# Lifts of the first group on three engines, and a group's gate products spread over four steps

### Which function is being tuned?

```python
x_norm = layer_norm(x, in_gamma, in_beta)
thought = x_norm[:, -1, :] @ agg_w + agg_b
for _ in range(K_STEPS):                      # 4 steps
    t = layer_norm(thought, pn_gamma, pn_beta)
    t = gelu(t @ d1_w + d1_b)                 # 512 -> 2048
    thought = thought + (t @ d2_w + d2_b)     # 2048 -> 512
broadcast = (thought @ bc_w + bc_b)[:, None, :]
gate = sigmoid(x @ gate_w + gate_b)           # x is (16, 100, 512)
out = x + gate * broadcast
return layer_norm(out, out_gamma, out_beta)   # after a layer norm of x ahead of it all
```

### Which lines change?

Group 3's turned rows get memory of their own (`x2c`). The 96 gate products of the groups 2 and 3 become one list: 14, 16, 10 and 12 of them stand in the four steps (before 19, 29, 10 and 12) and 44 behind the last step (before 26). Group 3's four turns are spread over the steps 2 and 3. The four lifts of the first group, all ScalarE's before, go to VectorE (0 and 3), ScalarE (1) and GpSimd (2), and the additions of 1 to the gates move behind.

```diff
--- before.py
+++ after.py
@@ -161,6 +161,8 @@
         heat = nc.alloc_sbuf_tensor_at("heat", [P, D], BF16, offset=at_t, align_bytes=32)
 
         x2a_h, x2a_l = parts_at([("x2a_h", GL), ("x2a_l", GL)], at_w)
+        x2c_h, = parts_at([("x2c_h", GL)], at_kv + 2 * KD * D * 4)
+        x2c_l, = parts_at([("x2c_l", GL)], at_o)
         att_h, att_l = parts_at([("att_h", GL), ("att_l", GL)], at_a)
 
         ctx_h, ctx_l = [None] * 2, [None] * 2
@@ -276,6 +278,7 @@
              "hid_ready", "down_done"))
         bc_done, bc_ready = sem("bc_done"), sem("bc_ready")
 
+        first_lifted = [sem(f"first_lifted{b}") for b in range(GB)]
         (lifted, back_done, o_ready, o_minus_ready, o_squares_ready, o_var_ready, o_rstd_ready,
          o_scaled, x_biased, out_ready, gate_raised) = (sem(n) for n in (
              "lifted", "back_done", "o_ready", "o_minus_ready", "o_squares_ready", "o_var_ready",
@@ -311,11 +314,11 @@
         def x2_parts(s):
 
 
-            return ((x2a_h, x2a_l), (x_h, x_l))[s] if s < 2 else (att_h, att_l)
+            return ((x2a_h, x2a_l), (x_h, x_l), (att_h, att_l), (x2c_h, x2c_l))[s]
 
         def x2_bank(s, b):
 
-            return ps_tr if s < 2 or b % 2 == 0 else ps_mm[1]
+            return ps_tr if s != 2 or b % 2 == 0 else ps_mm[1]
 
         def gates_of(g, s):
 
@@ -348,6 +351,11 @@
                     body(g, s)
             for s in range(GB):
                 body(NG - 1, s)
+
+        def lift_operands(s):
+
+
+            return (gates_of(0, s), bc_half[:, :, s].unsqueeze(2).to_broadcast([P, KD, L]))
 
         passed = {n: sem(f"{n}_passed") for n in ("pe", "act", "dve", "pool")}
 
@@ -655,7 +663,7 @@
 
             def turn_x2(s, b):
 
-                if s < 2:
+                if s != 2:
                     if s or b:
                         pe.wait_ge(tr2_used, GB * s + b)
                 elif b == 1:
@@ -853,11 +861,13 @@
 
 
             parts_of_gate = 3 * KD
-            later = {2: 19, 3: 10}
-
-            def gate_products(n, first, count):
+            whole = KD * parts_of_gate
+
+            def gate_products(first, count):
+
 
                 for i in range(first, first + count):
+                    n, i = 2 + i // whole, i % whole
                     m, j = divmod(i, parts_of_gate)
                     if j == 0:
                         pe.wait_ge(kept["fg"], KD * n + m - 1)
@@ -912,9 +922,10 @@
                 turn_thought(s + 1)
                 if half == 0:
                     turn_x2(n, 0)
-                    turn_x2(n, 1)
+                    if n == 2:
+                        turn_x2(n, 1)
                 else:
-                    gate_products(n, later[n], 4)
+                    gate_products(14 + 26 * (s // 2), 4)
 
                 pe.wait_ge(tht_ready, s + 2)
                 for k in range(KD):
@@ -923,19 +934,21 @@
                                        start=(k == 0), stop=(k == KD - 1))
                 mm.then_inc(up_done, 1)
                 if half == 0:
-                    turn_x2(n, 2)
+                    turn_x2(n, 2 if n == 2 else 1)
                 else:
-                    gate_products(n, later[n] + 4, 2)
+                    if n == 3:
+                        turn_x2(n, 3)
+                    gate_products(18 + 26 * (s // 2), 2)
                 for h in range(2):
                     pe.wait_ge(up_kept, 2 * s + h + 1)
                     for i in range(2):
                         t = pe.transpose(hid_bank[h][:, i * P:(i + 1) * P],
                                          hid[:, (2 * h + i) * P:(2 * h + i + 1) * P], ident[:, :])
                     t.then_inc(upt_done, 1)
-                if half == 0:
+                if s == 0:
                     turn_x2(n, 3)
-                else:
-                    gate_products(n, later[n] + 6, 3)
+                elif half:
+                    gate_products(20 + 26 * (s // 2), 3)
 
                 pe.wait_ge(w_loaded["d2"], 32)
                 carry_in(s + 1)
@@ -948,20 +961,21 @@
                                            start=False, stop=(n8 == 15))
                 mm.then_inc(down_done, 1)
                 if s == STEPS - 1:
-                    gate_products(3, 19, 3)
+                    gate_products(49, 3)
                     return
                 if half == 0:
-                    gate_products(n, 0, 4)
+                    if n == 3:
+                        turn_x2(n, 2)
+                    gate_products(30 * (s // 2), 4)
                     spread_mean(s + 2)
-                    gate_products(n, 4, 3)
+                    gate_products(30 * (s // 2) + 4, 3)
                     spread_var(s + 2)
-                    gate_products(n, 7, later[n] - 7)
+                    gate_products(30 * (s // 2) + 7, 7 if s == 0 else 3)
                 else:
-                    gate_products(n, 28, 4)
+                    gate_products(23, 4)
                     spread_mean(s + 2)
-                    gate_products(n, 32, 3)
+                    gate_products(27, 3)
                     spread_var(s + 2)
-                    gate_products(n, 35, 13)
 
 
             bank_use.update({0: ("fg", KD - 1), 1: ("fg", KD)})
@@ -989,20 +1003,23 @@
 
             pe.wait_ge(th_ready, 1)
             pe.transpose(ps_pt[:, 1, 0:P], thought, ident[:, :]).then_inc(tht_done, 1)
-            gate_products(3, 22, 4)
+            gate_products(52, 8)
             pe.wait_ge(w_loaded["bc"], 16)
             pe.wait_ge(tht_ready, STEPS + 2)
             in_strips(ps_s[:, 0, :], [(th_t[:, k, :], bc[:, k, :]) for k in range(KD)]).then_inc(up_done, 1)
 
-            gate_products(3, 26, 3)
+            gate_products(60, 4)
             pe.wait_ge(up_kept, 2 * STEPS + 1)
             pe.transpose(ps_pv[:, 0:P], hid[:, 0:P], ident[:, :]).then_inc(bc_done, 1)
-            gate_products(3, 29, 9)
+            gate_products(64, 8)
 
             def back(g, s):
 
                 i = GB * g + s
-                pe.wait_ge(lifted, i + 1)
+                if is_first(g):
+                    pe.wait_ge(first_lifted[s], 1)
+                else:
+                    pe.wait_ge(lifted, i - GB + 1)
                 if is_first(g):
                     if s >= 2:
                         pe.wait_ge(kept["fg"], KD * NG + s - 3)
@@ -1011,8 +1028,8 @@
                 for k in range(KD):
                     t = pe.transpose(back_bank[s][0:L, k * P:(k + 1) * P], lift[:, s, k, :], ident[:, :])
                 t.then_inc(back_done, 1)
-                if is_first(g) and s == 0:
-                    gate_products(3, 38, 10)
+                if is_first(g) and s < 3:
+                    gate_products(72 + 6 * s, 12 if s == 2 else 6)
 
             each_out(pe, back)
 
@@ -1328,12 +1345,17 @@
                 act.activation(warm[:, 1:2], ones[:, 0:1], ACT.Gelu).then_inc(warmed, 1)
                 if half == 0:
                     keep_x2(n, 0)
-                    keep_x2(n, 1)
+                    if n == 2:
+                        keep_x2(n, 1)
                 act.wait_ge(up_done, s + 1)
                 for h in range(2):
                     cols = slice(h * D // 2, (h + 1) * D // 2)
                     act.activation(hid[:, cols], ps_s[:, 0, cols], ACT.Copy).then_inc(up_kept, 1)
-                if half == 0:
+                if s:
+                    keep = {2: 1, 3: 3}.get(s)
+                    if keep:
+                        keep_x2(3, keep)
+                else:
                     keep_x2(n, 2)
                 for h in range(2):
                     act.wait_ge(z_ready, 2 * s + h + 1)
@@ -1341,17 +1363,15 @@
                                    z_t[:, h * 8 * B:(h + 1) * 8 * B].rearrange("p (f b) -> p f b", b=B), ACT.Gelu
                                    ).then_inc(hid_ready, 1)
                 if half == 0:
-                    keep_x2(n, 3)
-                    keep_gate(n, 0)
-                else:
-                    for m in range(1, KD if n == 2 else 2):
-                        keep_gate(n, m)
+                    keep_x2(n, 3 if n == 2 else 2)
+                keep_gate(2, s)
 
             for s in range(STEPS):
                 think(s)
 
             act.wait_ge(up_done, STEPS + 1)
             act.activation(hid[:, 0:P], ps_s[:, 0, 0:P], ACT.Copy).then_inc(up_kept, 1)
+            keep_gate(NG - 1, 0)
 
             def raise_gate(g, s):
 
@@ -1361,12 +1381,12 @@
                 for k in range(KD):
                     row = bc_half[:, k, bass.ds(i, 1)]
                     c = act.activation(lift[:, s, k, :], gates_of(g, s)[:, k, :], ACT.Copy, scale=row)
-                c.then_inc(lifted, 1)
+                c.then_inc(first_lifted[s] if is_first(g) else lifted, 1)
 
             def measure_out(g, s):
 
                 i = GB * g + s
-                if not (isinstance(g, int) and i >= NG * GB - 2):
+                if not (isinstance(g, int) and (i < 2 or i >= NG * GB - 2)):
                     raise_gate(g + (s + 2) // GB, (s + 2) % GB)
```

(38 more changed lines are left out.)

### What does the profiler show before the change?

One profiled execution on the slowest core, in us unless ns is written; L12 is line 12 of the kernel. 1 busy time (PEld: TensorE's weight loads), 2 busy tenths in 40 slices (PEclk: granted clock), 3 DMA queues, 4 the chain that ended last, 5 costly groups with the idle time before them and its releaser, 6 DMA issues.

```text
span 395.7 us, 8827 instructions
## 1 busy us (share of the span) xinstructions
PE 350.0 (88%) x3431; PEld 287.2 (73%) x3432; DVE 258.3 (65%) x526; ACT 178.8 (45%) x384; POOL 117.1 (30%) x125
## 2 busy tenths in 40 slices
PE   1999989999999999999999999889999999993541
PEld 0587877799789789888779988789976677582320
DVE  1767889407899353989552988957147444138996
ACT  1285654541654431366451266741232222149892
POOL 1310534071434030243311242622000100017784
PEclk9999999999999999999999999999999999997555
DMA  7964040000020000010000003073790000101333
GB/s 222 333 180 112 6 182 2 0 2 2 0 76 2 2 1 0 0 44 31 0 0 2 0 2 108 2 301 127 269 383 4 2 2 2 43 2 43 89 98 104
DMA packets 7173, 27.48 MB, mean 69 GB/s; under 512 B 1286, under 2 KB 1670, under 8 KB 5598
## 3 DMA queue, kind: packets, MB, share of 16 engines
q1 hardware_dynamic: 7134, 26.96, 20.2%
HBM read 23.65 MB, written 3.28 MB: 68 GB/s over the span
## 4 chain that ended last, share of the span: by engine, by line
PE 52%; DVE 16%; ACT 12%; issue 11%; POOL 4%; DMA 2%; SPq 1%; DVEq 0%; ACTq 0%; POOLq 0%
PE ps_mm L494 29%; PE ps_mm L866 5%; PE ps_heads L947 4%; PE ps_heads L628 3%; PE ps_heads L922 3%; DVE kv_arena L1537 3%; DVE probs_t L1535 3%; DVE probs_t L1545 2%; ACT kv_arena L1129 2%; ACT kv_arena L1086 2%; PE ps_pv L642 2%; ACT kv_arena L1120 2%; DVE kv_arena L1899 2%; ACT c_arena L1363 2%; PE ps_heads L614 1%
## 5 line engine op out<-in xcount | busy, mean ns | idle before, releaser
L1968 POOL TENSOR_TENSOR kv_arena<-kv_arena,probs_t 100x720 f32<-100x720 f32 x32 | 45.6, 1427 | 76.8 <-DVE probs_t L1550 75.6
L1120 ACT ACTIVATE kv_arena<-kv_arena 100x720 f32<-100x720 f32 x32 | 25.6, 801 | 62.1 <-DVE kv_arena L1537 62.1
L494 PE MATMUL ps_mm<-c_arena,wkv_arena 128*128 128x360 f32 x128 | 43.9, 482 | 0.0
L1936 POOL TENSOR_TENSOR ctx_l<-c_arena,ctx_h 128x384 fp32r<-128x384 f32 (+5 forms) x24 | 16.0, 695 | 56.2 <-ACT ctx_h L1097 56.2
L494 PEld LDWEIGHTS ps_mm<-c_arena,wkv_arena 128*128 128x128 f32 x128 | 23.2, 194 | 12.0 <-issue 2.4
L1545 DVE TENSOR_REDUCE probs_t<-kv_arena 100x8 f32<-100x720 f32 x32 | 28.7, 897 | 4.0 <-ACT kv_arena L1120 4.0
L1535 DVE TENSOR_REDUCE probs_t<-ps_heads 100x8 f32<-100x720 f32 x32 | 28.9, 902 | 3.7 <-PE ps_heads L614 3.6
L1056 ACT ACTIVATE t_arena<-ps_mm,half_gate_b 128x400 f32<-128x400 f32 x16 | 9.5, 593 | 45.8 <-PE ps_mm L866 26.7
L1537 DVE TENSOR_TENSOR kv_arena<-ps_heads,probs_t 100x720 f32<-100x720 f32 x32 | 29.1, 908 | 1.1
L1558 DVE SCALAR_TENSOR_TENSOR t_arena<-t_arena,ps_mm 128x400 f32<-128x400 f32 x16 | 9.1, 570 | 30.2 <-PE ps_mm L494 30.2
L628 PE MATMUL ps_heads<-ident,kv_arena 100*90 100x100 f32 x256 | 27.4, 249 | 0.8 <-DVE kv_arena L1537 0.4
(11 more groups left out here) (208 smaller groups left out, 869.6 us busy)
## 6 DMA issues: line engine op xcount, KB each, us to landing
w_arena<-in_d SPq DMA_DIRECT2D x2, 2048.0 KB, 8.5
kv_arena<-in_d SPq DMA_DIRECT2D x2, 2048.0 KB, 11.5
out<-kv_arena SPq DMA_DIRECT2D x16, 200.0 KB
c_arena<-in_ctx_tail SPq DMA_DIRECT2D x4, 720.0 KB, 5.1
x<-in_x SPq DMA_DIRECT2D x1, 2400.0 KB
wkv_arena<-in_wk SPq DMA_DIRECT2D x1, 1024.0 KB, 5.9
a_arena<-in_wq SPq DMA_DIRECT2D x1, 1024.0 KB, 11.1
stage<-in_wv SPq DMA_DIRECT2D x1, 1024.0 KB, 11.2
```

The lines of the kernel that those rows point to most:

```text
L494: mm = pe.matmul(ps_mm[bank][0:rows, 0:cols], lhs, rhs, start=(n == 0), stop=(n == len(mats) - 1))
L1120: act.activation(w, w, ACT.Exp, scale=SCALE).then_inc(raised, 1)
L1936: s = pool.tensor_tensor(low, raw, high.bitcast(F32), ALU.subtract)
L1968: pool.tensor_tensor(w, w, inv, ALU.mult).then_inc(divided, 1)
```

### How long did it take before?

| | before |
|---|---|
| time, median of 3 runs | 397.73 us |
| the profiled execution | 397.6 us |
| its span | 395.7 us |
| TensorE matmul busy | 350.0 us (88%) |
| VectorE busy | 258.3 us (65%) |
| ScalarE busy | 178.8 us (45%) |
| GpSimd busy | 117.1 us (30%) |
| chain that ended last, by engine | PE 52%, DVE 16%, ACT 12%, issue 11%, POOL 4% |

### What happened to the run time?

New time over old: 1.0034, so close to no change.

The changed kernel takes 399.09 us, the median of 12 runs (398.33 to 400.69), against 398.0 us (397.53 to 398.55) for the kernel before. The ratio is 1.0034 with a 95% interval of 1.0020 to 1.0047, so it is slower, by about 1.4 us.

A forecast was written before the change was run, and what follows sets the result against it. Bound first by the thinking steps' serial chain, then by VectorE's sequences every 2.23 us. Steps gain 2.45 - 1.2 = 1.25 us, the stage behind loses 0.85 us: 0.4 us faster, 397.3 us, range 396.0 to 398.4.

The forecast's parts named there:

- some 0.85 and 0.9 us go: First and second step, ahead of the thought's turn: 7 gate products for 12 and none for 13 save 0.85 and 0.9 us.
- The gains ahead of the turns: First and second step: fewer gate products save 0.85 and 0.9 us, group 3's second turn leaving its place about 0.45 us.
- the turn that left its place: Group 3's second turn, which waited for a gate's tanh and held up the up product; its leaving saves about 0.45 us.
- The last turn gone from ahead of the third down product: Third step: group 3's last turn no longer stands ahead of the down product, saving another 0.25 us.
- the turn ahead of the mean: Third step: one turn comes ahead of the mean, costing 0.4 us.
- the turn and the wait for VectorE's low part in the fourth step: A turn ahead of the hidden transposes, and group 3's first product waiting for VectorE's low part, together cost 0.8 us.
- Sum of the steps: All four steps: gains of 2.45 us less costs of 1.2 us, a net gain of 1.25 us.
- Behind the steps: After the last step: 18 more products, 3.3 us; broadcast 0.9 us later; this stage loses 0.85 us.
- the two additions of 1 ahead of the fifth: VectorE adds 1 to two gate blocks ahead of the fifth sequence, at 0.36 us each.
- the fourth sequence wait for the last product and its tanh: Behind the steps: the fourth sequence waits for these and starts about 0.15 us later than before.
- The lifts on three engines: Behind the steps: lifts no longer wait for ScalarE, so the first three sequences catch up.
- The way to slower that the prediction named: Fourth step's waits and late broadcast cost a microsecond more than counted: 398.4 us; chance of slower by over 0.2% 0.20.

### Why was the prediction wrong?

The prediction was 397.3 us, 0.4 us faster than before, in a range of 396.0 to 398.4 us. The kernel took 399.09 us against 398.0 us in the same runs, ratio 1.0034 (1.0020 to 1.0047).

**The step that failed.** The prediction said that with 7 products for 12 in the first step, and none for 13 in the second, "some 0.85 and 0.9 us go" from in front of the turn of the thought. Most of that went. But none for 13 leaves TensorE idle for 1.41 us, and the prediction counted that idle time at nothing, without a reason. The granted clock fell from 1.00 (2.4 GHz) to 0.50 (1.2 GHz) for about 3.4 us behind it, just where the serial chain puts the third up product: 4.75 us instead of 3.64 us, and 0.2 us more in the turns ahead of it. This is the main cause of the loss, and the whole of it was missing from the forecast. With seven useless matmuls put into the gap and nothing else changed, the clock stayed at 1.00, the up product took 3.64 us, and the ratio to the kernel before fell from 1.0034 to 1.0007 (0.9997 to 1.0018), 1.1 us. In the kernel before, 11 products left out in that place, with 0.93 us of idle time, gained 1.2 us (ratio 0.9971), while 13 left out, with 1.62 us, lost 0.8 us (ratio 1.0021); that this loss is the clock's is argued, since its one profiled execution kept the clock and was fast (397.36 us). The fall was seen directly in all four profiled kernels with an idle time of 1.41 us in that place.

The prediction's other terms can be tested on the kernel with the filled gap, which is the change without the fall of the clock. It is level with the kernel before (0.27 us slower at the last finish by the traces), where 0.4 us faster was forecast. So of the 1.9 us between forecast and traces (0.4 us faster, 1.47 us slower), the clock is 1.2 us, and 0.7 us are terms of the wrong size: 0.45 us in the steps (1.25 us forecast, 0.80 us measured) and about 0.2 us behind them.

**The gains ahead of the turns.** Forecast 0.85 us for the first step and 0.9 + 0.45 us for the second and the turn that left its place. The second up product started 0.67 us earlier, the third another 1.19 us (1.37 us with the gap filled). The forecast was right in kind, and 0.18 us and 0.16 us too large as the changed kernel ran. The prediction has TensorE in its 13 products until 323.7 us; by the chain they end at 323.88 us (321.38 + 2.50), and 323.70 us is where the timeline starts the turn of the thought. That group 3's second turn waited for a gate's tanh is in that chain right behind them:

```profile
323.90 0.60 ACT t_arena L1056
```

**The last turn gone from ahead of the third down product.** Forecast 0.25 us, measured 0.04 us from the end of the up product to that of the down product (5.38 us against 5.42 us).

**The costs in the third and fourth step.** Forecast 0.4 us for the turn ahead of the mean, measured 0.24 us between the third down product and the fourth up product. Forecast 0.8 us for the turn and the wait for VectorE's low part in the fourth step, measured 0.94 us (10.20 us against 9.26 us from the start of the up product to the end of the down product). With that turn and the product behind it moved out of the way, it took 9.42 us, so these two are where the time went, as forecast.

**Sum of the steps.** Forecast a gain of 1.25 us. At the end of the fourth down product the kernel with the gap filled had gained 0.80 us, and the changed kernel had lost 0.38 us.

**Behind the steps.** The broadcast came 0.91 us later after the last step, as forecast (0.9 us). The fourth sequence lost 0.63 us there, not 0.15 us, and the fifth 1.19 us, not 0.85 us; the two additions of 1 ahead of the fifth are 0.63 us of it (forecast 0.72 us). The prediction had the fourth sequence wait for the last product and its tanh. It did, but in the changed kernel ScalarE reached that tanh at the same moment, having done the third sequence's squares first (squares' variance at 360.13 us, last product 359.91 to 360.26 us, tanh 360.30 us). With 18 products left out the kernel gained nothing (ratio 1.0033); with the tanh also moved ahead of the squares, the fourth sequence started 1.1 us earlier than with the products alone left out, 0.45 us of it because the turn back ahead of it ran at full clock again, and the ratio was 1.0001 (0.9985 to 1.0017). That kernel still had the fall in the third step (up product 5.01 us), so the stage behind the steps costs about as much as the clock. It isn't the main error, since 0.85 us of its cost were forecast; no run took both away. The lifts on three engines did what was forecast for them: after the broadcast the second and third sequence started 1.1 and 1.4 us earlier than before, and none of it reached the fifth.

**The rival.** The way to slower that the prediction named, the fourth step and the late broadcast costing a microsecond more than counted, was not it: these two together cost 0.15 us more than counted (0.94 + 0.91 us against 0.8 + 0.9 us). The fall of the clock was not among its rivals.

What stays open is what part of the changed kernel's wider spread (398.33 to 400.69 us against 397.53 to 398.55 us) the clock explains. With the gap filled the times were 397.64 to 399.12 us, which points to it, but the changed kernel's times don't order by the mean clock alone (398.61 and 400.69 us at 0.957 and 0.958). The mean clock can't settle whether the fall came in every execution: the profiled one had it at a mean of 0.957, above the 0.956 of the kernel before, because its low stretch in the output stage began at 366.0 us and not at 360.8 us.

### What carries over to other kernels?

Filler work between the links of a serial chain had two jobs here: it used the time, and it kept TensorE's clock up. Before taking filler away from in front of a link, look at how long TensorE will be idle there and what runs at full clock behind; shorten the filler to what ends just before the link is ready, rather than to nothing, and use useless matmuls where no useful ones are left. When an engine's late piece releases a stage, look also at what stands ahead of the consumer in its own engine's order: taking away one of two waits that end together can gain nothing, as it did here.

### What did the runs show of the hardware?

An idle time of TensorE of 1.41 us was enough for the granted clock to fall to 0.50, within an otherwise dense stretch: busy 2.00 of 2.00 us just before. It fell so in each of the four profiled kernels that have this idle time. Idle times of 0.93 us and, in the changed kernel's own third step, 0.76 us left it at 1.00. But the length of one idle time doesn't decide it alone. In the output stage of the kernel before, TensorE was idle for 1.32 us and 1.43 us with only 0.64 us of work between, and the clock stayed at 1.00 until about 360.8 us, so that the turn back behind the 1.43 us still took 0.64 us and only the next one 1.09 us:

```profile
359.09 0.64 PE L1012 MATMUL ps_mm<-ident,c_arena 128*100 128x128 f32 x4 [1.43 <-ACT c_arena L1363]
361.23 1.09 PE L1012 MATMUL ps_tr<-ident,c_arena 128*100 128x128 f32 x4 [1.50 <-DVE kv_arena L1899]
```

With an idle time of 1.62 us in the second step, the one profiled execution kept the clock, and ten executions of twelve had a lower mean clock and were slower. So the profiled execution of a kernel may miss what most of its executions do; look at the times and mean clocks of all of them. A mean clock alone doesn't say where the low stretch lies. The Trainium skill, "TensorE: Matmul & The Clock Gate", section "What's actually happening", says that where the clock changes varies from run to run of one kernel, and the differing executions agree.

The two lifts of 128x400 on VectorE took 0.58 us and 1.24 us, while GpSimd did its own lift of the same shape in 1.16 us (352.55 to 353.71 us of the changed kernel's span):

```profile
352.90 1.24 DVE L1900 TENSOR_TENSOR c_arena<-t_arena,c_arena 128x400 f32<-128x400 f32 x1
```

The other four profiled kernels with these lifts show the same two durations within 0.01 us. The first began 0.14 us ahead of GpSimd's and took about as long as a two-input VectorE operation of the same shape that reads PSUM (0.57 us, L1618); the second began while GpSimd's ran and ended 0.43 us after it. The Trainium skill, "GPSIMD Engine Reference", section "1. Specifications", says that GpSimd shares its SBUF interfaces with VectorE and that they contend where VectorE has two inputs in SBUF. The second lift agrees with that, but no run took GpSimd's lift away, so the cause of its extra 0.66 us is argued and not shown.
